# A residual and gating stage written anew: sums in place in a ring of four sequences, bias over the whole array, table stored by ScalarE's queue

## The diff under test

The sums of `finish` are made in place in the buffer that x was loaded to, a ring of four sequences (`x2` is gone), and the loops are unrolled. The projection has three PSUM banks instead of two. The logits are made with the tokens as weights, so they come out with tokens on the partitions and are not turned back. The bias's three parts stand in rows 0 to 2 of an array of 128 rows whose other rows are zero, and the ones have 128 rows; the split is made before the first stage and w is loaded after it. The table is stored by ScalarE's queue. The output of the last sequence is stored in two halves, and the waits for the last stores stand in the next block, `choose`.

```diff
+class Early:
+    def __init__(self, nc, ctx):
...
+        self.bo_rows = mem.sb("f_bo_rows", [P, D], BF16)
+        self.ones = mem.sb("f_ones", [P, P], BF16)
...
-    SEQS = 2
-    STEP = SEQS * TILES
-    PROJ, STAT, NORM, TURN, LOGITS, SHIFT, NORM2, BACK, CENTRE, SHARE = 3, 4, 7, 8, 9, 10, 11, 11, 12, 13
+    OSEQS, XSEQS, TSEQS = 2, 4, 2
+    YBANKS = 3
+    XRING, RING = XSEQS * TILES, TSEQS * TILES
+    STAT, NORM, TURN, LOGITS, SHIFT, NORM2, CENTRE, SHARE = 1, 4, 5, 6, 7, 8, 9, 10
...
-    xb = mem.sb("f_x", [P, STEP, D])
-    x2 = mem.sb("f_x2", [P, STEP, D])
+    xb = mem.sb("f_x", [P, XRING, D])
...
+    def load_x(sp, s):
+        if s >= XSEQS:
+            sp.wait_ge(out_out[s % XSEQS], 16 * (s // XSEQS))
+        sp.dma_start(xb[:, ring(s, XSEQS)], x_v[s]).then_inc(x_in[s % XSEQS], 16)
     def load_first(sp, attended):
...
+        for s in range(OSEQS):
+            load_o(sp, attended, s)
+            load_x(sp, s)
+        for s in range(OSEQS, XSEQS):
+            load_x(sp, s)
     def sync(sp, attended):
...
+        for s in range(B):
+            if s + OSEQS < B:
+                load_o(sp, attended, s + OSEQS)
+            if XSEQS <= s + XSEQS - 1 < B:
+                load_x(sp, s + XSEQS - 1)
+            if s < B - 1:
+                store_out(s, 0, (s + 1) * TILES)
+        half = TILES // 2
+        for i in (0, half):
+            store_out(B - 1, i, (B - 1) * TILES + i + half)
...
-            if k % TILES == 0:
-                dve.wait_ge(x_in[s], 16 * (it + 1))
-                if past(it):
-                    dve.wait_ge(out_out[s], 16 * it)
+            if n % TILES == 0:
+                dve.wait_ge(x_in[s % XSEQS], 16 * (s // XSEQS + 1))
             dve.wait_ge(y_done, n + 1)
-            nc.vector.tensor_tensor(x2[:, k], ps_y[:, k % 2, 0:D], xb[:, k], ALU.add).then_inc(x2_done, 1)
+            nc.vector.tensor_tensor(xb[:, n % XRING], ps_y[:, n % YBANKS, 0:D], xb[:, n % XRING], ALU.add
+                                    ).then_inc(x2_done, 1)
...
+        def store_tab(s):
+            act.wait_ge(yn_done, (s + 1) * TILES)
+            act.wait_ge(scores_done, (s + 1) * TILES)
+            act.dma_start(table_v[s], tab[:, ring(s, TSEQS)]).then_inc(tab_out[s % TSEQS], 16)
...
             for c in range(DC):
-                mm = nc.tensor.matmul(ps_lT[0:E, (k // LGROUP) % 2, i * P:(i + 1) * P], wg[:, c], xfT[:, k % 2, c],
+                mm = nc.tensor.matmul(ps_l[:, s % 2, i * E:(i + 1) * E], xfT[:, n % 2, c], wg[:, c],
                                       start=(c == 0), stop=(c == DC - 1))
...
-        def turn_back(it, k, n):
...
@@ project_attend_finish
+            early.load_bias(sp, t["b_out"], t["ident"])
             first.sync(sp, load_pairs)
+            early.load(sp, t["w_out"], t["w_gate"])
             second.sync(sp, stored, load_finish)
             third.sync(sp, attended)
...
+            early.split_bias(dve)
             first.vector(dve)
             second.vector(dve)
-            third.vector(dve, {6: invert_last})
+            third.vector(dve, {3: invert_last})
...
@@ choose
             for buf, name in ((ident, "ident"), (same, "same"), (before, "before"), (bits, "bits")):
                 sp.dma_start(buf[:], consts[name]).then_inc(consts_in, 16)
+            finished(sp)
```

More of the change, by code:

```diff
@@ L866, in attend, with load_bias, load, split_bias @@
             scale_second, scale_last)
-def finish(nc, ctx, own, x, on_dram, w_out, b_out, w_gate, ident_d, table, out, gate):
-    SEQS = 2
-    STEP = SEQS * TILES
-    PASSES = B // SEQS
+class Early:
+    def __init__(self, nc, ctx):
+        mem = Alloc(nc, ctx)
+        self.nc = nc
+        self.ident = mem.sb("f_ident", [P, P])
+        self.w = mem.sb("f_w", [P, DC, D])
+        self.wg = mem.sb("f_wg", [P, DC, E])
+        self.bo = mem.sb("f_bo", [PARTS, D])
+        self.bo_rest = mem.sb("f_bo_rest", [PARTS, D])
+        self.bo_part = mem.sb("f_bo_part", [PARTS, PARTS, D], BF16)
+        self.bo_rows = mem.sb("f_bo_rows", [P, D], BF16)
+        self.ones = mem.sb("f_ones", [P, P], BF16)
+        self.bias_in = mem.sem("f_bias_in")
+        self.consts_in = mem.sem("f_consts_in")
+        self.rows_set = mem.sem("f_rows_set")
+        self.bias_done = mem.sem("f_bias_done")
+    def load_bias(self, sp, b_out, ident_d):
+        sp.dma_start(self.bo[:], b_out.rearrange("(o n) -> o n", o=1).to_broadcast([PARTS, D])).then_inc(self.bias_in, 16)
+        sp.dma_start(self.ident[:], ident_d).then_inc(self.bias_in, 16)
+    def load(self, sp, w_out, w_gate):
+        sp.dma_start(self.w[:], w_out.rearrange("(c p) n -> p c n", p=P)).then_inc(self.consts_in, 16)
+        sp.dma_start(self.wg[:], w_gate).then_inc(self.consts_in, 16)
+    def split_bias(self, dve):
+        nc, ident, rows = self.nc, self.ident, self.bo_rows[0:PARTS]
+        nc.vector.memset(self.ones[:], 1.0).then_inc(self.rows_set, 1)
+        nc.vector.memset(self.bo_rows[:], 0.0).then_inc(self.rows_set, 1)
+        dve.wait_ge(self.bias_in, 32)
+        dve.wait_ge(self.rows_set, 2)
+        left = self.bo
+        for v in range(PARTS):
+            if v > 0:
+                dve.wait_ge(self.bias_done, 3 * v)
+            nc.vector.tensor_copy(self.bo_part[:, v], left[:]).then_inc(self.bias_done, 1)
+            dve.wait_ge(self.bias_done, 3 * v + 1)
+            nc.vector.tensor_tensor(self.bo_rest[:], left[:], self.bo_part[:, v], ALU.subtract).then_inc(self.bias_done, 1)
+            if v == 0:
+                nc.vector.tensor_scalar(rows, self.bo_part[:, 0], ident[0:PARTS, 0:1], None, ALU.mult
+                                        ).then_inc(self.bias_done, 1)
+            else:
+                nc.vector.scalar_tensor_tensor(out=rows, in0=self.bo_part[:, v], scalar=ident[0:PARTS, v:v + 1],
+                                               in1=rows, op0=ALU.mult, op1=ALU.add).then_inc(self.bias_done, 1)
+            left = self.bo_rest
@@ L875, in finish @@
+def finish(nc, ctx, own, early, stores, x, on_dram, table, out, gate):
+    TILES_ALL = B * TILES
     GROUP = 2
-    PROJ, STAT, NORM, TURN, LOGITS, SHIFT, NORM2, BACK, CENTRE, SHARE = 3, 4, 7, 8, 9, 10, 11, 11, 12, 13
-    LGROUP = 4
+    OSEQS, XSEQS, TSEQS = 2, 4, 2
+    YBANKS = 3
+    XRING, RING = XSEQS * TILES, TSEQS * TILES
+    STAT, NORM, TURN, LOGITS, SHIFT, NORM2, CENTRE, SHARE = 1, 4, 5, 6, 7, 8, 9, 10
     a, mem = Alloc(nc, ctx), Alloc(nc, own)
-    ident = mem.sb("f_ident", [P, P])
@@ L907, in finish @@
     lrec = mem.sb("f_lrec", [P, TILES])
-    ps_y = mem.ps("f_ps_y", [P, 2, 512])
+    ps_y = mem.ps("f_ps_y", [P, YBANKS, 512])
     ps_xT = mem.ps("f_ps_xT", [P, 2, 4, P])
-    ps_lT = mem.ps("f_ps_lT", [P, 2, LGROUP * P])
     ps_l = mem.ps("f_ps_l", [P, 2, 512])
-    consts_in = a.sem("f_consts_in")
     set_up = a.sem("f_set_up")
[L915 to L919, removed]
+    o_in = [a.sem(f"f_o_in{s}") for s in range(OSEQS)]
+    x_in = [a.sem(f"f_x_in{s}") for s in range(XSEQS)]
+    out_out = [stores.sem(f"f_out_out{s}") for s in range(XSEQS)]
+    tab_out = [stores.sem(f"f_tab_out{s}") for s in range(TSEQS)]
     y_done = a.sem("f_y_done")
@@ L964, in load_x @@
[L964 to L969, removed]
-    def load_first(sp, attended):
[L972 to L978, removed]
@@ L980, in sync @@
-    def sync(sp, attended):
[L981 to L1019, removed]
@@ new lines, in steps, with tile, ring, load_o @@
+    def steps(body, last_lag):
+        for j in range(TILES_ALL + last_lag):
+            body(j)
+    def tile(j, lag):
+        return j - lag if 0 <= j - lag < TILES_ALL else None
+    def ring(s, seqs):
+        return slice((s % seqs) * TILES, (s % seqs + 1) * TILES)
+    def load_o(sp, attended, s):
+        if s >= OSEQS:
+            sp.wait_ge(y_done, (s + 1 - OSEQS) * TILES)
+        attended(sp, s + 1)
+        sp.dma_start(o[:, s % OSEQS], o_v[s]).then_inc(o_in[s % OSEQS], 16)
+    def load_x(sp, s):
+        if s >= XSEQS:
+            sp.wait_ge(out_out[s % XSEQS], 16 * (s // XSEQS))
+        sp.dma_start(xb[:, ring(s, XSEQS)], x_v[s]).then_inc(x_in[s % XSEQS], 16)
@@ new lines, in load_first, with stored, store_out @@
+    def load_first(sp, attended):
+        for s in range(OSEQS):
[3 more added lines that the diff above has]
+            load_x(sp, s)
+    def stored(sp):
+        for s in range(XSEQS):
+            sp.wait_ge(out_out[s], 16 * len(range(s, B, XSEQS)) + (16 if s == (B - 1) % XSEQS else 0))
+        for s in range(TSEQS):
+            sp.wait_ge(tab_out[s], 16 * len(range(s, B, TSEQS)))
+    def sync(sp, attended):
+        def store_out(s, i, last):
+            first = s * TILES + i
+            sp.wait_ge(base4_done, last // 4)
+            sp.wait_ge(base_done, last - last // 4)
+            sp.dma_start(out_v[s, :, i:last - s * TILES], xb[:, first % XRING:first % XRING + last - first]
+                         ).then_inc(out_out[s % XSEQS], 16)
+        for s in range(B):
[8 more added lines that the diff above has]
```

(186 more changed lines are left out.)

167 lines of the change are left out of this document (50 added, 117 removed).

## The program it belongs to

```python
x = x + attention(layernorm(x)) @ Wout + bout      # x: 8 x 1024 x 256
xf = layernorm(x)                                  # then the mixture of experts on xf
scores = softmax(xf @ gate_w.T)                    # 8 experts
vals, idx = top_k(scores.T, 1024)                  # the tokens of each expert
y = layernorm(xf[idx]) * ln_w + ln_b
out = gelu(y @ fc1.T + b1) @ fc2.T + b2
xf = xf.at[idx].add(out * vals)
return x + xf
```

## Baseline

| | |
|---|---|
| time, median of 3 runs | 2326.22 us (2322.04 to 2328.96) |
| profiled execution: its own time / its span | 2336.65 us / 2333.8 us |
| mean granted TensorE clock | 0.942 |
| TensorE, VectorE, ScalarE, GpSimd busy | 89%, 84%, 65%, 28% |
| window 1646 to 1668 us: TensorE busy, clock | 20.54 us of 22, 0.88 |
| window 1668 to 1675 us: TensorE busy, clock, DMA | 0.61 us of 7, 0.78, 354 GB/s |
| window 1675 to 1800 us: TensorE busy, VectorE busy, clock, DMA | 97.65 us, 69.51 us, 0.82, 133 GB/s |

### Its profile

How to read it: one execution, slowest core, us unless ns; L and a number is a source line. 1 busy time by engine, 2 the same in 40 slices (tenths; PEclk the granted TensorE clock), 3 DMA queues, 4 the chain that set the end, 5 groups by cost and what they waited for, 6 DMA issues and landing times. The chain is left out here.

```text
span 2333.8 us, 53856 instructions
## 1 busy us (share of the span) xinstructions
PE 2072.6 (89%) x16812; PEld 1055.1 (45%) x16812; DVE 1951.5 (84%) x3220; ACT 1511.4 (65%) x2858; POOL 648.8 (28%) x864
## 2 busy tenths in 40 slices
PE   6777699999999999999999999999768218999998
PEld 3334233333333333333333333334445117998997
DVE  7888789999999999999999999994546667988864
ACT  3444278888888888888888888884223103455433
POOL 7788101110111110111111011112435013655553
PEclk9999589999999999999999999999879558999999
DMA  3667624444334344333444434433444122343342
GB/s 96 217 222 201 185 54 82 80 81 80 77 73 78 81 79 82 76 74 75 82 79 82 78 75 74 80 67 120 155 146 145 59 74 72 83 101 84 86 83 29
DMA packets 152669, 224.66 MB, mean 96 GB/s; under 512 B 34855, under 2 KB 105098, under 8 KB 152586
## 3 DMA queue, kind: packets, MB, share of 16 engines
q1 hardware_dynamic: 140262, 206.61, 36.7%
q0 software_dynamic: 12288, 17.05, 4.4%
q10 hardware_dynamic: 36, 0.02, 0.0%
HBM read 129.45 MB, written 93.06 MB: 95 GB/s over the span
## 5 line engine op out<-in xcount | busy, mean ns | idle before, releaser
L761 DVE TENSOR_REDUCE a_mx<-a_sm 128x2 f32<-128x1024 f32 x1024 | 1235.6, 1224 | 70.1 <-PE a_sm L709 54.2
L836 ACT ACTIVATE a_prob<-a_st 128x512 f32<-128x512 f32 x2048 | 1113.6, 597 | 180.0 <-PE a_st L672 149.2
L709 PE MATMUL a_sm<-a_k,a_q 48*128 48x512 f32 x2048 | 759.2, 460 | 9.3 <-DVE a_mx L761 7.6
L672 PE MATMUL a_st<-a_q,a_k 50*128 50x512 f32 x2048 | 761.2, 452 | 5.8 <-DMA a_q<-a_mrow 5.8
L696 PE MATMUL a_pv<-a_prob,a_v 128*32 128x256 f32 x8192 | 660.7, 394 | 23.0 <-ACT a_oraw L843 22.4
L672 PEld LDWEIGHTS a_st<-a_q,a_k 50*128 50x128 f32 x2048 | 312.8, 187 | 415.1 <-ACT a_prob L836 395.5
L696 PEld LDWEIGHTS a_pv<-a_prob,a_v 128*32 128x32 f32 x8192 | 162.2, 108 | 404.9 <-issue 198.5
L811 POOL TENSOR_TENSOR a_v<-a_v_raw,a_zero 128x256 f32<-128x256 f32 x64 | 39.7, 622 | 1049.1 <-DMA a_v_raw<-values 900.6
L709 PEld LDWEIGHTS a_sm<-a_k,a_q 48*128 48x128 f32 x2048 | 306.3, 189 | 21.2 <-DVE a_mx L761 19.2
L1779 ACT ACTIVATE e_hT<-e_ps_h,e_b1b 128x512 f32<-128x512 f32 x128 | 88.3, 690 | 213.3 <-PE e_ps_h L1816 203.0
L1816 PE MATMUL e_ps_o<-e_w_high,e_hT_high 128*128 128x256 f32 x512 | 146.9, 287 | 2.8 <-DVE e_biased L1681 2.8
(11 more groups left out here) (148 smaller groups left out, 2354.0 us busy)
## 6 DMA issues: line engine op xcount, KB each, us to landing
qkv_parts<-p_parts SPq DMA_DIRECT2D x64, 512.0 KB
a_q<-qkv_parts SPq DMA_DIRECT2D x128, 128.0 KB, 3.5
a_k<-qkv_parts SPq DMA_DIRECT2D x128, 128.0 KB, 4.3
attended<-a_oraw SPq DMA_DIRECT2D x64, 256.0 KB, 3.8
e_w<-in_fc_dram SPq DMA_DIRECT2D x16, 1024.0 KB, 5.4
token_table<-f_tab SPq DMA_DIRECT2D x8, 1056.0 KB, 7.1
p_x<-in_x_dram SPq DMA_DIRECT2D x16, 512.0 KB, 8.1
values<-p_values SPq DMA_DIRECT2D x8, 1024.0 KB, 19.6
```

What stands on the lines that cost most here:

```text
L672: nc.tensor.matmul(st[:, slot % RING], kb[rows, q.buf, jt * P:(jt + 1) * P], qb[rows, q.buf, ic * CHUNK:(ic + 1) * CHUNK], start=True, sto ...
L709: mm = nc.tensor.matmul(sm[:, slot, h], qb[rows, q.buf, qt * P:(qt + 1) * P], kb[rows, q.buf, kc * CHUNK:(kc + 1) * CHUNK], start=True, st ...
L761: nc.vector.tensor_reduce(mx[:, qt, kc, :], sm[:, slot], AX.X, ALU.max, negate=True).then_inc(max_done, 1)
L836: nc.scalar.activation(prob[:, jt % 2, h, ic * CHUNK:(ic + 1) * CHUNK], st[:, slot % RING], ACT.Exp, scale=DH ** -0.5).then_inc(drained, 1)
```

## A guess before measuring

It took finish to be bound by VectorE's waits for stores and, between them, TensorE's pace. Terms 51 + 8 + 6 + 3 + 3 - 6 = 65, less some 4, gave 61 us: 2265 us expected, range 2249 to 2284.

## Timing with the edit

The edit saved 3.5% of the run time.

The kernel after takes 2242.63 us (median of 4 runs, 2240.44 to 2249.14) against 2326.27 us: a ratio of 0.9647, 95% interval 0.9622 to 0.9672, or 83.6 us less. The forecast was 2265 us with a lower bound of 2249; the kernel came out 22 us faster than the forecast.

The account below looks back on a forecast made before the run.

Parts of the forecast that it names:

- the term of 8 us: In finish's logits on TensorE: turning back (16 times 1.05 us) goes, wider weight loads cost half; gain 8 us.
- an early start: Before finish's first product: the bias is split long before, so the 4.24 us there shrink by some 3.
- so the 51 us go: In finish: VectorE's 51.3 us in 5 waits for older sequences' stores vanish with in-place sums in a ring of four.
- The term of 6 us for the lower clock: In finish: without stalls TensorE need not restart at the lower clock (first group 2.05 instead of 1.13 us); perhaps 6 us.
- The 4 us that the forecast took off for waits in place of the stalls: In finish: some 4 us of other waits replace the stalls, taken off the summed gain of 65 us.
- a gain of some 3: At finish's start: with the bias split early, the 4.24 us before the first product shrink by some 3.
- 5 for a late o: As attention ends: x and o loads issued ahead of small transfers may make the third sequence's o late, about 5 us.
- 1 at the very start: At the kernel's very start: the bias's loads cost about 1 us.
- the 6 us taken off: The costs set against the gain: about 5 us for the third sequence's late o, about 1 for the bias's loads.
- The end, "some 3": Between last gate and search: VectorE's 5.80 us wait for stores moves into the search; some 3 us come back.
- The table's stores on ScalarE's queue: In finish: storing the table from ScalarE's queue costs issue time on an engine with idle time; no size given.

## Review

### Why the prediction was wrong

The direction was right, the time was not: 61 us less were forecast and 83.6 us were measured, below the lower bound of 2249 us. The main causes of the outcome are two. The stores of the old kernel were issued late, behind a load that waited for a later sequence; putting all stores of the old kernel in the order in which they become ready, and nothing else, gives 47.9 us. And the loads of weights for TensorE's small products left gaps; giving the old kernel the new forms of those products (the bias over 128 rows of the array, the logits with the tokens as weights and not turned back), and nothing else, gives 24.6 us. Both together, without the ring of four sequences, the in place sums, the early bias, the third bank or ScalarE's queue, give 75.6 us (68 to 86) of the about 82 that the whole change gives there by its ratio.

- **The step that failed: "the logits' matmuls now load 128 columns of weights each; I estimate that half of it stays, a gain of 8 us".** The prediction priced the products by their own durations, added the turning back of the logits and gave the new bias nothing. What counted were the gaps between products. In the old kernel TensorE's loads stood idle, with nothing to wait for, for 0.17 to 0.33 us before those of the bias (3\*128), of the logits (128\*8), of the turning back (8\*128) and of the projection behind the logits; in the new one every load is 128\*128 and these gaps are gone. A tile went from 2.18 us, and about 2.4 with the turning back, to 1.64. The wider loads of the logits did not take back half of the gain: the stretch around them became shorter by a further 0.32 us a tile, beside 0.25 for the turning back and 0.22 around the bias. VectorE then sets the pace at 1.89 us, which caps the gain. The new forms gave 24.6 us in the old kernel and 27.7 in the old kernel with its stores in order; with the old forms put back into the new kernel, and with them two banks of the projection instead of three, it loses 31.6 us. This is the term of 8 us, mis-sized by 17 to 24.
- **The bias, which the prediction had only as an early start.** Widened from 3 to 128 rows in the old kernel, and nothing else, it gave 13.8 us, although one such product takes 0.273 us in the new form and 0.278 in the old. The row of the product shows nothing of it; the idle time before its weight load does, which was 24.3 us in the old kernel and none with 128 rows. The Trainium skill, "TensorEngine Tiling (Array Packing)", section Key Properties, says that changing the tiling mode drains TensorE. The gaps, 0.17 to 0.33 us each, would fit that rule if a load of 3 rows or 8 columns counts as another mode, which no run here shows.
- **"A store is then waited for only by a load needed two sequences later, so the 51 us go."** They went, but the mechanism was half seen. The prediction credited the ring of four, and did not see why the stores were late: the second sequence's data were complete at 1659.1 us and its store was issued at 1666.07, behind a load of attended values that waited for TensorE to finish the third sequence. Two sequences of buffer are enough at the old pace once the stores are issued when they are ready (5.4 us of waits instead of 51.3). Whether the ring alone, with the old order of issue, would do as well was not tried. The waits stood at five sequences, the third to the seventh, and not at every one from the third on. With only the output's stores moved, the gain was 20.7 us, since ScalarE then waited 23.6 us for the table's stores, which stood behind the same load. At the new pace, with the new forms and two sequences of buffer, one store was waited for 8.0 us and four others 0.6 us each, and a sequence took 16.0 us against 15.1 in the new kernel, which has no such waits.
- **The term of 6 us for the lower clock was too large.** Outside its waits for stores the old kernel's 64 sums took 147.7 us (199.0 less 51.3). With its stores in order they took 146.9 (152.3 less 5.4), although the clock granted in the middle of the stage was 0.98 and not 0.83: 0.8 us. With the new forms the old kernel took 122.4 us outside these waits with the five stalls (175.4 less 53.0) and 118.3 with the stores in order (128.8 less 10.5): 4.1 us. The tiles after a restart were slower (2.08 us for a tile's projection instead of 1.13), but TensorE had two tiles ready when a stall ended. So the lower clock cost some 1 us at the old pace and at most 4 at the new one. The 4 us that the forecast took off for waits in place of the stalls did not come either: what is left before the sums is 3.1 us of waits for TensorE.
- **The start: a gain of some 3 was forecast, against 5 for a late o (the attended values) and 1 at the very start.** TensorE did start sooner, 1.4 us after its last product of attention instead of 4.2. But the first sum came at 1606.2 instead of 1606.5 us, since VectorE stood until 1606.00 before a reciprocal of attention's denominators, with the first product of the stage done by about 1604.1. The third sequence's o was not late (0.2 us of waits for o). What the early loads of x delayed were these denominators: VectorE waited another 6.42 us for the last of them after its third sum. That this is near the 6 us taken off is luck, as it is another wait than the one forecast.
- **The end, "some 3", was right:** from the last gate to the first score 7.5 us instead of 10.4; the wait for the stores shrank by 4.6 us and the one for the constants grew by 1.7.
- **The table's stores on ScalarE's queue** were rightly held to be harmless, and they are also worth nothing that shows: stored by SyncE again, at the right place, the new kernel's time is 0.9655 of the old one's, against 0.9647. The Trainium skill, "DMA: Bandwidth & Descriptors", section Issuing engines are not separate DMA queues, says that the issuing engine changes little beyond the issue itself; this pair of runs agrees.

The terms as measured: 51.3 for the stalls, 32.0 for the pace (76.9 less 51.3, plus the 6.4 that the new wait took back), 0.3 for the start, 0.4 and 2.9 for the end, less 6.4: 80.5 us. The two profiled executions are 86.5 us apart, and 6.1 of that lie in the search and the experts, which the change does not touch: from the first score on 505.2 us before and 499.1 after. In the eight other kernels that were run it was 497.8 to 499.8, so the 505.2 belong to that one execution, which was also 10 us over its median.

What stays open is how the rest divides. By their times the old kernel with both causes mended and the new one cannot be told apart (75.6 and about 82 us less, with intervals that overlap). Their traces differ by 9.2 us from the first sum to the first score (151.2 and 142.0 us): 6.7 in the sums, where the new kernel has the 6.4 us wait for denominators and the other the 10.5 us for stores, and 2.5 behind them. How much of it is the ring, the third bank, the unrolled loops or the early bias was not tried apart.

### What to carry to other kernels

Before crediting a deeper ring for a store that lands late, compare the time when its data are complete with the time of its issue; if an unrelated load with a later wait stands ahead of it in the same engine's program, move the store, and look at the next store in line as well. Price a small product by the distance from its neighbours' starts, not by its own row: where the weight loads show "issue" gaps around a small shape, try zeros that fill the array: they were cheaper here. When one engine's pace falls, cap the gain at the next engine's.

### What the runs showed of the hardware

- A product with 3 rows of weights between products with 128 rows made a tile 0.21 us longer than one with 128 rows of which 125 are zero, 13.8 us over 64 tiles, with nearly equal durations in their own rows (0.278 and 0.273 us). The Trainium skill, "TensorE: Matmul & The Clock Gate", section LDWEIGHTS (loading the stationary operand), says that a load's time goes by its columns and not by its rows; the loads nearly agree (0.091 us for 3 rows and 0.098 for 128, both of 128 columns), and the cost is outside of them.
- Logits with the tokens as weights loaded 128 columns for 8 columns of output and still were cheaper in place than loads of 8 columns between loads of 128: 0.36 us from their first product to the next projection instead of 0.54.
- Five stalls of 8 to 12 us with restarts at the lower clock cost hardly more than their own length: 0.8 us over the stage with the old forms, and 4.1 us with the new ones, where the five were of 10 to 11 us and one of 8.0 us was left in the run that they are compared with.
- Stores of 1 MB landed in 4.8 us (median) when the transfers were spread at 252 GB/s, and in 8.7 us when they came in bursts after a common wait, at a lower mean rate of 153 GB/s.
